# Differential attention: row maxima taken by halves, turned in the score banks on ScalarE and GpSimd, and products in two column parts

### What is the reference?

```python
scores = jnp.einsum('bhtd,bhsd->bhts', q * scaling, k)      # B=4, 32 maps, T=1024, hd=8
attn_w = jax.nn.softmax(scores.astype(jnp.float32), axis=-1)
aw = attn_w.reshape(B, 16, 2, T, T)
aw = aw[:, :, 0] - lam * aw[:, :, 1]
attn = jnp.einsum('bhts,bhsd->bhtd', aw, v)
# ... norm of each head, output projection, residual, layer norm, top-2 of 8 experts
```

### What was edited?

The queries of a quad are treated in two halves of 512. A half has 16 items of maxima, and each half has its own turn, so two turns a quad of 16 columns in place of one of 32. The turn's matmul writes a score bank (`eps`) and takes a place in the order of scores and exponentials, in the fifth of a half's eight units; ScalarE copies it out, and GpSimd splits it into three bf16 parts with four operations. VectorE has reduces alone. The maxima run 24 items ahead. The eight product matmuls of a unit (four, each done in two passes) are issued in two parts of 256 query columns, one after the second score and one after the fourth. ScalarE's copy of the accumulator moves to before the last exponential of a half's second unit. The q stack is laid out by halves, and loaded with two DMAs where one was; the order of loads and placements on SyncE's queue is changed, the load of w1 with it.

```diff
-LOAD_INC = 16 * (2 * (len(Q_PART) + len(K_PART)) + 1)
+LOAD_INC = 16 * (2 * (2 * len(Q_PART) + len(K_PART)) + 1)
...
+HALF = ITEMS // 2
+TURN_UNIT = (HALF - AHEAD) // 2
+FIRST_TURN = 1
+SLOTS = 4 * UNITS + 2
...
+            sp.dma_start(g["ks"][r][dst], rows(g["kd"], K_PART[n])).then_inc(g["loaded"][r], 16)
+            for h in range(2):
+                sp.dma_start(g["qs"][r][dst, h], rows(g["qd"], Q_PART[n])[:, :, h * BLK:(h + 1) * BLK]).then_inc(g["loaded"][r], 16)
...
+        def slot_of(q, u, n):
+
+            h, v = divmod(u, ST)
+            return FIRST_TURN + SLOTS * q + 4 * u + n + h + (4 * v + n > 4 * TURN_UNIT + 2)
...
         @block.sync
...
+            for q in range(1, NBUF):
                 load_quad(sp, g, q, q)
+                if q < 3:
+                    place(q - 1)
             for n in range(NEXP):
                 sp.dma_start(g["w1s"][:, n], g["w1"][n].rearrange("(c p) h -> p c h", p=P)).then_inc(g["w_loaded"], 16)
...
             for q in range(QUADS):
+                if q:
+                    store(q - 1)
+                    place(2 * q + 1)
+                    if q + NBUF - 1 < QUADS:
+                        sp.wait_ge(pv, 2 * UNITS * q)
+                        load_quad(sp, g, (q - 1) % NBUF, q + NBUF - 1)
+                if q + 1 < QUADS:
+                    place(2 * q + 2)
+            store(QUADS - 1)
...
         @block.gpsimd
...
+            for m in range(TURNS):
+
+                pool.wait_ge(edone, turn_slot(m) + 1)
+                if m:
+                    pool.wait_ge(mplaced, PLACES * m)
+                pool.tensor_tensor(mparts[:, 0, :], mrow[:], unit[:], ALU.mult).then_inc(mstep, 1)
+                pool.wait_ge(mstep, 3 * m + 2)
+                pool.tensor_tensor(mres[:], mrow[:], mparts[:, 0, :], ALU.subtract).then_inc(mstep, 1)
+                pool.wait_ge(mstep, 3 * m + 3)
+                pool.tensor_tensor(mparts[:, 1, :], mres[:], unit[:], ALU.mult).then_inc(mstep, 1)
+                pool.wait_ge(mstep, 3 * m + 4)
+                pool.tensor_tensor(mparts[:, 2, :], mres[:], mparts[:, 1, :], ALU.subtract).then_inc(msplit, 1)
...
         @block.tensor
...
+            def turn(m):
+
+                if m < TURNS:
+                    pe.wait_ge(mtaken[1], HALF // 2 * (m + 1))
+                e = turn_slot(m)
+                if e > 2:
+                    pe.wait_ge(edone, e - 2)
+                pe.matmul(eps[e % 3][0:HALF, 0:P], negmax[m % 2][:], g["ident"][:], start=True, stop=True).then_inc(escore, 1)
...
+            def product(w, side):
+
+                q, u = divmod(w, UNITS)
+                cols = slice(side * BLK // 2, (side + 1) * BLK // 2)
+                if side == 0:
+                    pe.wait_ge(edone, slot_of(q, u, 3) + 1)
                 i = u % ST
+                if i == 0 and w and side == 0:
+                    pe.wait_ge(okept, w // ST)
                 for f in range(4):
+                    last = pe.matmul(ops[32 * f:32 * f + VW, cols], vs[q % NBUF][:, i, (f // 2) * VW:(f // 2 + 1) * VW],
+                                     probs[u % NPROB][:, f, cols], start=(i == 0 and side == 0), stop=(i == ST - 1 and side == 1))
                 last.then_inc(pv, 1)
...
+            for w in range(UNITS * QUADS):
+
+                q, u = divmod(w, UNITS)
+                i = 2 * w + HALF + AHEAD
+                if u % ST == 0:
+                    pe.wait_ge(mplaced, PLACES * (w // ST + 1))
+                score(q, u, 0)
+                max_half(i, 0)
+                score(q, u, 1)
+                max_half(i, 1)
+                if w >= LAG:
+                    product(w - LAG, 0)
+                score(q, u, 2)
+                max_half(i + 1, 0)
+                if u % ST == TURN_UNIT:
+                    turn(w // ST + 1)
+                score(q, u, 3)
+                max_half(i + 1, 1)
+                if w >= LAG:
+                    product(w - LAG, 1)
...
         @block.vector
         def _(dve):
...
+            for i in range(QUADS * ITEMS):
+                m, col = i // HALF, item_of(i)[4]
+                dve.wait_ge(mscore[i % 2], i // 2 + 1)
+                if i % HALF == 0 and m > 1:
+                    dve.wait_ge(msplit, m - 1)
+                dve.tensor_reduce(negmax[m % 2][:, col:col + 1], mps[i % 2][:], AX.X, ALU.max, negate=True).then_inc(mtaken[i % 2], 1)
 
         @block.scalar
...
+            turn(0)
+            for w in range(UNITS * QUADS):
+                q, u = divmod(w, UNITS)
                 for n, f in enumerate(F_ORDER):
+                    e = slot_of(q, u, n)
+                    if n == 3 and u % ST == LAG - 1 and w > ST:
+                        keep(w // ST - 1)
+                    if n == 3 and u % ST == TURN_UNIT:
+                        turn(w // ST + 1)
+                    act.wait_ge(escore, e + 1)
+                    if n == 0 and w >= NPROB:
+                        act.wait_ge(pv, 2 * (w - NPROB + 1))
+                    act.activation(probs[w % NPROB][:, f, :], eps[e % 3][:], ACT.Exp).then_inc(edone, 1)
+            keep(TURNS - 1)
```

More of the change, by code:

```diff
@@ L45 @@
 NBUF = 4
-LOAD_INC = 16 * (2 * (len(Q_PART) + len(K_PART)) + 1)
+LOAD_INC = 16 * (2 * (2 * len(Q_PART) + len(K_PART)) + 1)
 UNITS = 2 * ST
 F_ORDER = (0, 2, 1, 3)
-EXPS = 4 * UNITS
-EBANK = tuple(e % 3 for e in range(EXPS - 1)) + (1,)
+HALF = ITEMS // 2
+TURN_UNIT = (HALF - AHEAD) // 2
+FIRST_TURN = 1
+SLOTS = 4 * UNITS + 2
 LAG = 2
@@ L108, in build @@
         with ExitStack() as stacks:
-            qs = [sb(stacks, f"a_q{r}", [P, 2, T], BF16) for r in range(NBUF)]
+            qs = [sb(stacks, f"a_q{r}", [P, 2, 2, BLK], BF16) for r in range(NBUF)]
             ks = [sb(stacks, f"a_k{r}", [P, 2, T], BF16) for r in range(NBUF)]
@@ L125, in load_quad @@
 def load_quad(sp, g, r, p):
[L127 to L134, removed]
+    for n in range(len(Q_PART)):
+        for grp in range(2):
+            dst = slice(grp * GROUP + n * HD, grp * GROUP + (n + 1) * HD)
+            rows = lambda parts, part: parts[part, p].rearrange("(j g) d t -> g d j t", g=2)[grp]
+            sp.dma_start(g["ks"][r][dst], rows(g["kd"], K_PART[n])).then_inc(g["loaded"][r], 16)
+            for h in range(2):
+                sp.dma_start(g["qs"][r][dst, h], rows(g["qd"], Q_PART[n])[:, :, h * BLK:(h + 1) * BLK]).then_inc(g["loaded"][r], 16)
+    sp.dma_start(g["vs"][r][:], g["vd"][p]).then_inc(g["loaded"][r], 16)
 def setup(nc, top, sb, pb, sem, g):
@@ L482, in attend @@
         probs = [sb(c, f"a_p{r}", [P, 4, BLK]) for r in range(NPROB)]
[L483 to L486, removed]
+        negmax = [sb(c, f"a_negmax{r}", [P, HALF]) for r in range(2)]
+        mrow = sb(c, "a_mrow", [HALF, P])
+        mres = sb(c, "a_mres", [HALF, P])
+        unit = sb(c, "a_unit", [HALF, P])
+        mparts = sb(c, "a_mparts", [HALF, 3, P], BF16)
         oT = sb(c, "a_oT", [P, T])
@@ L496, in attend, with turn_slot, item_of, place @@
         block = c.enter_context(nc.Block())
-        FREE = 1
-        FREE_P = NPROB
         PLACES = 16 * 6
[L501 to L526, removed]
+        TURNS = 2 * QUADS
+        def slot_of(q, u, n):
+            h, v = divmod(u, ST)
+            return FIRST_TURN + SLOTS * q + 4 * u + n + h + (4 * v + n > 4 * TURN_UNIT + 2)
+        def turn_slot(m):
+            return 0 if m == 0 else slot_of((m - 1) // 2, (m - 1) % 2 * ST + TURN_UNIT, 2) + 1
+        def item_of(i):
+            q, k = divmod(i, ITEMS)
+            h, k = divmod(k, HALF)
+            grp, j, t = 1 - k % 2, k // ST, k // 2 % TT
+            return q, grp, j, h * TT + t, grp * ST + j * TT + t
         @block.sync
         def _(sp):
-            def place(r, count):
-                sp.wait_ge(msplit, count)
+            def place(m):
+                q, h = divmod(m, 2)
+                sp.wait_ge(msplit, m + 1)
                 for j in range(3):
@@ L535, in place @@
                         row = grp * GROUP + TERMS + j
[L536 to L542, removed]
+                        sp.dma_start(qs[q % NBUF][row:row + 1, h].rearrange("a f (t c) -> a (f t) c", c=P), mparts[grp * ST:(grp + 1) * ST, j, :]).then_inc(mplaced, 16)
@@ L543, in _, with store @@
+            def store(q):
+                sp.wait_ge(okept, 2 * (q + 1))
+                sp.dma_start(g["od"][q], oT[:]).then_inc(ostored, 16)
+            for q in range(1, NBUF):
                 load_quad(sp, g, q, q)
+                if q < 3:
+                    place(q - 1)
             for n in range(NEXP):
                 sp.dma_start(g["w1s"][:, n], g["w1"][n].rearrange("(c p) h -> p c h", p=P)).then_inc(g["w_loaded"], 16)
-            place(0, 1)
-            load_quad(sp, g, 3, 3)
@@ L550, in period @@
[L550 to L557, removed]
-            for q in range(QUADS):
-                period((0, q), lambda n: q + n, q + 1 < QUADS, q + NBUF < QUADS)
-            sp.wait_ge(ostored, 16 * QUADS + FREE)
+            for q in range(QUADS):
+                if q:
```

(155 more changed lines are left out.)

### Where does the old version spend its time?

The page is one execution under the profiler, slowest core; times in us unless marked ns, Lnnn a source line. Parts: engine busy times, 40 slices in busy tenths (PEclk is TensorE's granted clock), DMA queues, the critical chain, the costliest instruction groups (busy, mean ns, idle before and its releaser), DMA issues. The chain is left out here.

```text
span 2203.8 us, 33093 instructions
## 1 busy us (share of the span) xinstructions
PE 1766.8 (80%) x11218; PEld 725.7 (33%) x11219; DVE 1669.8 (76%) x2264; ACT 1337.9 (61%) x2514; POOL 210.4 (10%) x212
## 2 busy tenths in 40 slices
PE   4878999999999999999999999986665539999910
PEld 2531222222222222222222222221565428888800
DVE  5879999999999999999999999970888632222235
ACT  1432888888888888888888888886222214444400
POOL 3430000000000000000000000000033320000066
PEclk7985999999999999999999999998777569999955
DMA  3663111111112112111112111002644122222255
GB/s 111 233 215 120 30 31 52 37 31 52 37 30 53 36 30 53 36 30 53 36 31 53 36 31 53 16 11 90 229 170 151 63 79 64 64 64 64 64 154 180
DMA packets 123310, 163.73 MB, mean 74 GB/s; under 512 B 26036, under 2 KB 85044, under 8 KB 123192
## 3 DMA queue, kind: packets, MB, share of 16 engines
q1 hardware_dynamic: 112824, 141.21, 20.9%
q0 software_dynamic: 6144, 16.79, 2.2%
q10 hardware_dynamic: 4224, 4.19, 0.5%
HBM read 96.07 MB, written 65.27 MB: 73 GB/s over the span
## 5 line engine op out<-in xcount | busy, mean ns | idle before, releaser
L664 DVE TENSOR_REDUCE a_negmax<-a_mps 128x1 f32<-128x1024 f32 x1024 | 1205.3, 1217 | 82.6 <-PE a_mps L578 67.2
L707 ACT ACTIVATE a_p<-a_eps 128x512 f32<-128x512 f32 x2048 | 1068.6, 604 | 284.0 <-PE a_eps L607 283.7
L578 PE MATMUL a_mps<-a_k,a_q 48*128 48x512 bf16 x2048 | 688.0, 394 | 24.2 <-DVE a_negmax L664 15.4
L607 PE MATMUL a_eps<-a_q,a_k 51*128 51x512 bf16 x2048 | 618.0, 383 | 55.0 <-ACT a_p L707 54.8
L617 PE MATMUL a_ops<-a_p,a_v 128*32 128x512 f32 x4096 | 552.2, 605 | 42.7 <-ACT a_oT L714 42.7
L607 PEld LDWEIGHTS a_eps<-a_q,a_k 51*128 51x128 bf16 x2048 | 154.3, 94 | 689.7 <-ACT a_p L707 640.2
L578 PEld LDWEIGHTS a_mps<-a_k,a_q 48*128 48x128 bf16 x2048 | 150.3, 94 | 214.5 <-DVE a_negmax L664 179.1
L1364 DVE TENSOR_SCALAR e_relu<-e_hps 128x512 f32<-128x512 f32 x73 | 50.5, 691 | 152.3 <-PE e_hps L1294 152.0
L1294 PE MATMUL e_hps<-e_xT,e_w 128*128 128x128 f32 x1168 | 147.8, 280 | 16.5 <-issue 16.1
L1294 PEld LDWEIGHTS e_hps<-e_xT,e_w 128*128 128x128 f32 x1168 | 138.3, 193 | 35.1 <-issue 32.8
L617 PEld LDWEIGHTS a_ops<-a_p,a_v 128*32 128x32 f32 x4096 | 88.2, 108 | 161.6 <-issue 87.2
(11 more groups left out here) (191 smaller groups left out, 1074.0 us busy)
## 6 DMA issues: line engine op xcount, KB each, us to landing
o_quads<-a_oT SPq DMA_DIRECT2D x32, 512.0 KB, 3.2
m_o<-o_quads SPq DMA_DIRECT2D x8, 2048.0 KB, 9.9
a_q<-q_parts SPq DMA_DIRECT2D x384, 32.0 KB
a_k<-k_parts SPq DMA_DIRECT2D x384, 32.0 KB
e_x<-x_rows SPq DMA_DIRECT2D x76, 128.0 KB, 2.1
y_rows<-e_y SPq DMA_DIRECT2D x72, 128.0 KB, 1.7
v_quads<-p_vaug SPq DMA_DIRECT2D x8, 1024.0 KB, 4.9
a_v<-v_quads SPq DMA_DIRECT2D x32, 256.0 KB
```

The costliest lines, as they stand in the source:

```text
L578: last = pe.matmul(mps[buf][:, hlf * BLK:(hlf + 1) * BLK], qs[r][rows, j, t * P:(t + 1) * P], ks[r][rows, j, hlf * BLK:(hlf + 1) * BLK], s ...
L607: pe.matmul(eps[EBANK[e]][:], ks[r][rows, f // 2, u % ST * P:(u % ST + 1) * P], qs[r][rows, f // 2, u // ST * BLK:(u // ST + 1) * BLK], st ...
L664: dve.tensor_reduce(negmax[par][:, col:col + 1], mps[buf][:], AX.X, ALU.max, negate=True).then_inc(mtaken[buf], 1)
L707: act.activation(probs[u % NPROB][:, f, :], eps[EBANK[4 * u + n]][:], ACT.Exp).then_inc(edone, 1)
```

### How long did it take before?

| | |
|---|---|
| median of three runs | 2207.14 us |
| the profiled execution | 2205.69 us, span 2203.8 us |
| mean granted TensorE clock | 0.913 |
| PE busy | 1766.8 us (80%) |
| DVE busy | 1669.8 us (76%) |
| ACT busy | 1337.9 us (61%) |
| POOL busy | 210.4 us (10%) |

### What was expected?

The prediction took VectorE's reduces to bound the attention stage, with ScalarE close behind. It summed 72 us steady saving, 20 us at the end and 10 us of costs to 82 us less: 2124 us, range 2092 to 2158.

### Faster or slower?

Faster: a run takes 5.0% less time than it did.

The changed kernel takes 2096.71 us (2094.92 to 2099.57), a ratio of 0.9504 [0.9487, 0.952]: 110 us less than the 2206.83 us measured beside it. The profiled execution's span is 2095.0 us at a mean granted clock of 0.909. Inside the forecast range, but, as the experiments show, largely for another reason.

A forecast was written before the change was run, and what follows sets the result against it.

The forecast's parts named there:

- VectorE sets the pace: Attention stage: VectorE's reduces, 1.193 us each and two a unit, were said to set the unit at 2.39 us.
- The steady term: Steady attention work: VectorE only reducing would save about 95 us over 1270 us; 72 us of it was counted.
- the total of 82 us: Whole kernel: the predicted net saving, 72 + 20 - 10 us.
- Halved products let scores reach ScalarE between them: Attention units: ScalarE's 0.33 us wait for scores should shrink and accumulator waits be absorbed; no separate saving given.
- the main term: Steady attention work: 72 us saved by taking turn, split and waits off VectorE.
- TensorE at about 2.1 us a unit: Attention units: TensorE, with more instructions, was estimated to need about 2.1 us, still under the unit's 2.39 us.
- Eight fewer units at the end: End of attention: maxima 24 items ahead instead of 40 leave eight fewer units after the last reduce, saving 20 us.
- the doubled q loads: Before the first scores: q loads double to 24 issues of about 0.41 us, costing some 5 us.
- placements behind long loads: Load queue, after the start: placements may stand behind the long loads; another 5 us allowed once.
- The slower side: Attention units: halved products at 0.9 us for 0.5 make units about 2.65 us, kernel about 2310 us; chance of slower 0.07.
- three quarters of 95 us: Steady attention work: the share counted on, 72 us, since turns and accumulator copies still interrupt twice a quad.

### Why the time was in the range, and the reason was not the one given

**The main cause.** The gain is the split of the products into two parts. Made alone in the kernel before, it takes the time from about 2207 to 2096.9 us, all of the whole change's 2096.7; taken out of the changed kernel alone, it gives 52 us back (2148.6 us). Before, the fp32 products of a unit (four 128x512 score tiles) stood as one block of about 1.0 us in TensorE's order. Behind it three scores filled the three banks that scores go to, the fourth waited until the first exponential had freed one, and the next block stood behind that fourth score, so that ScalarE waited 0.33 us in every unit and a unit closed on itself in 2.39 us. With two blocks of 0.57 us, each behind two scores, no score is seen to wait for a bank in the steady units, and over 200 us ScalarE's waits for scores fall from 35.2 us to 9.4; TensorE's stream goes on at 1.106 us a half unit, 2.21 a unit.

**The step that failed: "VectorE sets the pace", at 1.193 us a reduce.** With the reduces of the kernel before cut to half their length, VectorE is idle for 85.6 of 200 us and the unit stays at 2.39 us. With the products split, VectorE does twenty reduces in 22.83 us, 1.142 each. The 1.193 was the loop's pace seen in VectorE's row, half of 2.39, in which a short wait is not listed. The trace before held the warning: the prediction took eight units in 20 us from a window with no reduces at all, and the units there follow one another at the same 2.39 us.

**The steady term: 72 us from freeing VectorE of turn, split and waits.** The third quad and those behind it gave 101.8 us, and mostly from another source; that the total of 82 us came near the measured 110, and the time into the range, is luck to that extent. With the products left whole the other parts of the change bring 58 us (2148.6 us), with the products split nothing more as the kernel stood: the kernel before with split products takes 37.89 us a quad, with VectorE busy for 198.21 of 200 us, and the whole change 37.7 us, paced by TensorE. The 0.2 us between them are lost again in quads that take up to 1.3 us more; what delays those was not tried. The whole change also starts its exponentials 15.1 us earlier than the split alone (188.84 for 203.89 us), but its first two quads take 12.7 us longer (90.28 for 77.59 us), which moving the w1 loads gives back (below).

**"Halved products let scores reach ScalarE between them."** The mechanism was right, and its weight was not: it stood beside the main term, without a price of its own, and was the main term.

**TensorE at about 2.1 us a unit.** This estimate was given without its working. It is 2.21, and no longer harmless: with VectorE's work halved in the changed kernel the quads stay at 37.69 us, so TensorE's stream, with the turn, the accumulator and the placed rows on top, now sets the pace.

**Eight fewer units at the end, 20 us.** With the maxima 24 items ahead in place of 40, it is 29.7 us from the last reduce to the last accumulator copy for 51.9, 22 us less. Where the units set the pace and not the reduces, that lead is counted at the start instead: the first exponential comes 15.9 us earlier, although the attention's first reduce comes 2.7 us later.

**The costs: 5 us for the doubled q loads, 5 us for placements behind long loads.** For the first there are the 2.7 us by which the first reduce comes later; no run singled it out. The second was mis-sized. Moving the loads of w1 from ahead of the first quad to behind the placements of quads 1 to 8 gives 13.1 us back (2083.6 us): 9.2 us in which TensorE stood, and a granted clock of 0.50 for 6 us after it. The Trainium skill, "DMA: Bandwidth & Descriptors", section Queues, rings and completion order, says that each DMA engine takes descriptors in the order of its ring; the trace agrees, the placements behind 4 MB of w1 ended the wait only at 237.65 us.

**The slower side: a half product nearly as dear as a whole one, 0.9 us for 0.5.** Half products hold TensorE for 0.57 us where a whole one held it for 1.0, so the split costs about 0.14 us of TensorE a unit. The 2.65 us a unit named for that case do not follow from the 2.1: two halves, each 0.4 us dearer, would make it 2.9. The other sums hold within some us: three quarters of 95 us are 71, not 72, and 2207 less 82 is 2125.

The Trainium skill, "Perfetto Trace Analysis", section Optimization Strategy, says of a gap that repeats on the engine that should be busy that there may be too little SBUF or PSUM for the next tile, by the number of buffers or the size of tiles. The trace before agrees: ScalarE's 0.33 us in every unit, with three banks and one large block between their fillings. The change gave no bank more; it made the block smaller, and no run tried a fourth bank.

### What carries over to other kernels?

Look for a stretch in which the engine that seems to set the pace has no work: if the units are as long there, another loop sets it. Where a long block stands in an engine's order between the fillings of a few banks, cut it and put the pieces between the fillings, before moving work from engine to engine: here it brought 110 us by itself, and of the 58 us that the other parts brought without it nothing was left on top of it. Keep small transfers that a computation waits for off a queue on which megabytes stand ahead, the more so as here the wait of 9.2 us was followed by 6 us at a granted clock of 0.50.

### What did the runs show of the hardware that was not expected?

A row that merges instructions without a shown wait can still hold waits: 16 reduces in 19.11 us in the kernel before and 20 in 22.83 us in the same kernel with split products are the same instruction, 1.19 and 1.14 us each. The matmuls for the maxima, which run beside the scores on other rows of the array, cost TensorE next to nothing: a half of a quad takes 18.83 us with the maxima's matmuls and 18.84 us at the end, without them. Taking away a wait of 9.2 us, by moving the w1 loads, brought 13.1 us: behind it lay 6 us at a granted clock of 0.50.
